# A four-layer graph network on one core: the node phase behind layer 1 with its sums on ScalarE, interleaved groups, loads alone on SyncE, and the bias as bf16 parts

## The chip, the cores and the metric

The program runs on one core of a Trainium2 chip. The metric is the device time of one execution in microseconds; the kernel before took 10536.11 us (median of 3 runs, 10534.25 to 10547.55). All times below that carry a position ("at 5831.18 us") are counted from the start of the profiled execution's span.

## The reference, cut to what matters

There are 12500 nodes with 128 features and 200000 edges, and four layers of message passing. Layer 1 sums messages by the edge's source, adds the sum's positive part to the features, and layer 2 begins with a normalisation and a linear map of those features:

```python
# layer 1 (L1)
h = x @ W_lin + b_lin
msg = h[col] + (edge_attr @ W_edge + b_edge)
return relu(segment_sum(msg, row))
# layer 2 (L2), its first step on nodes; pw, pb are the map and its bias
messages = (h[src] @ pw + pb) * W
# the normalisation ahead of a layer
def _layernorm(x, axis=-1, eps=1e-05):
    m = jnp.mean(x, axis=axis, keepdims=True)
    v = jnp.var(x, axis=axis, keepdims=True)
    return (x - m) / jnp.sqrt(v + eps)
```

## The kernel before, in words

The program is a row of phases, each its own block of instructions for the five engines, with a barrier of all engines behind it: a front phase, an edge phase for layer 0, a node phase, a scatter phase (layer 1's edges), **the node phase behind layer 1** (`node_phase(nc, k, a, 1, 2)`, called post = 1, pre = 2), the edge phase of layer 2, and so on. Only this one node phase is changed, beside a few small instructions of the front phase.

The features X stay in SBUF for the whole program: 98 columns of 128 nodes, in NG = 14 groups of GT = 7. For each group of the changed phase:

- SyncE loads seven partial sums (`SUMS`) that the scatter phase left in HBM (`by_src`), 448 KB each, into one of two buffers `part` (`load`), and stores the finished table rows, 448 KB, to `tab2` (`store`), in one program order: after two loads ahead, it alternates load(g + 2) and store(g).
- VectorE adds the seven sums and adds their positive part to X (`finish`: one add over 2688 columns, then four operations over 896), takes the mean, subtracts it (`center`: cen), sums the squares that ScalarE makes (`deviation`), divides by the deviation (`norm`: h), adds h to X, and for the group before it adds the bias `pb` to the product that stands in PSUM and so writes the table rows (`table`).
- ScalarE squares cen (one activation of 896 columns), takes the square root, and copies the transposed h from PSUM (`transposed`, hT).
- TensorE transposes h (seven 128 by 128 into psA) and multiplies hT by `pw` (seven fp32 products into one of two buffers psC).

Each engine takes its instructions in the order in which the code issues them. `ch.link` makes VectorE wait until its own last instruction is complete; `ch.step` doesn't. The front phase also splits a bias of layer 2 (`fb`) into three bf16 parts on three partitions; a matmul of those parts with ones adds the bias in PSUM (used in layer 2's edge phase, not here, before the change).

Of the kernel before, what the change touches and what calls it, by code (L numbers as in the profile page):

```python
# [116 lines left out]
def front_phase(nc, k, a):  # L117
# [9 lines left out]
    with Phase(nc, "front") as ph:  # L127
# [28 lines left out]
        fb, fb_sum = ph.sb("fb", [3, 4 * D]), ph.sb("fb_sum", [3, 4 * D])  # L156
        fb_part, pick = ph.sb("fb_part", [3, 4 * D], BF), ph.sb("pick", [P, 3])
# [37 lines left out]
            (k.pw[:, :], a["L2_gnn_pw"]), (k.pb[:, :], a["L2_gnn_pb"].to_broadcast([P, D])),  # L195
# [6 lines left out]
        ] + [(fb[:, j * D:(j + 1) * D], a["L2_gnn_fb2"].to_broadcast([3, D])) for j in range(4)]  # L202
# [89 lines left out]
        def _(v):  # L292
# [145 lines left out]
            def prepare():  # L438
# [17 lines left out]
                ch.step(v.tensor_copy(k.fb2[:, :], fb_sum[:, :]))  # L456
# [125 lines left out]
def node_phase(nc, k, a, post, pre):  # L582
# [10 lines left out]
    with Phase(nc, f"n{post}{pre}") as ph:  # L593
# [50 lines left out]
        def _(sp):  # L644
            ph.give_credits(sp)

            def load(g):
# [5 lines left out]
                if post == 1:  # L653
                    if g >= 2:
                        sp.wait_ge(rows_used, g - 1)
                    for t in range(SUMS):
                        sp.dma_start(part[q][:, t, :, :], nodes(k.by_src[t][0:P * NT, :])[:, group(g), :]).then_inc(part_in[q], 16)

            def store(g):
# [8 lines left out]
                elif pre == 2:  # L668
                    sp.dma_start(nodes(k.tab2)[:, group(g), :], tab[q][:, :, :]).then_inc(tab_out[q], 16)
# [4 lines left out]
            load(0)  # L674
            load(1)
            for g in range(NG):
                if g + 2 < NG:
                    load(g + 2)
                store(g)
# [38 lines left out]
        def _(v):  # L718
# [26 lines left out]
            def finish(g):  # L745
# [17 lines left out]
                elif post == 1:  # L763
                    pt = part[q]
                    v.wait_ge(part_in[q], (g // 2 + 1) * (16 * SUMS))
                    ch.link(v.tensor_tensor(pt[:, 0:3, :, :], pt[:, 0:3, :, :], pt[:, 3:6, :, :], ALU.add))
                    ch.step(v.tensor_tensor(y[:, :, :], pt[:, 0, :, :], pt[:, 1, :, :], ALU.add))
                    v.tensor_tensor(y2[:, :, :], pt[:, 2, :, :], pt[:, 6, :, :], ALU.add).then_inc(rows_used, 1)
                    v.wait_ge(dve_step, ch.base + ch.n)
                    v.wait_ge(rows_used, g + 1)  # L770
# [88 lines left out]
        def _(act):  # L859
# [47 lines left out]
            if post == 0:  # L907
                weights(0)
# [1056 lines left out]
```

## Time and profile before

| | |
|---|---|
| Median of 3 runs | 10536.11 us |
| Profiled execution, whole time | 10540.08 us |
| Its span | 10538.3 us |
| VectorE busy in the span | 5845.6 us (55%) |
| ScalarE busy | 2255.3 us (21%) |
| GpSimd busy | 7717.3 us (73%) |
| Changed phase: first load issued | at 5820.51 us |
| Changed phase: next phase's first load issued | at 6063.01 us |

The span runs from the first to the last instruction of the trace. An engine's share of busy time is an average over phases with different limits: GpSimd, the busiest over the whole, does nothing in the changed phase. Shares of one phase are therefore read from that phase's own rows.

### The profile page before, as it was taken

What the parts mean: (1) busy time and instruction counts of PE and PEld (TensorE: products, weight loads), DVE (VectorE), ACT (ScalarE), POOL (GpSimd) and SP (SyncE); (2) the same over time, 40 slices, a digit from 0 to 9 for tenths busy, and PEclk for the clock granted to TensorE, in tenths of its full rate; (3) what the DMA queues carried; (4) which work ended last, traced back from release to release, by engine and by line L of the source; (5) the groups of instructions that cost most, each with busy time, mean ns of one, the idle gap of its engine ahead of it and who ended that gap; (6) DMA issues with size and microseconds to landing.
All of it is one profiled execution on the core that took longest, in us unless ns stands there. A gap on an engine that the chain in (4) does not pass through costs nothing. (4 is left out here: it accounts for less than half of the span.)

```text
span 10538.3 us, 101524 instructions
## 1 busy us (share of the span) xinstructions
PE 5441.3 (52%) x26343; PEld 4445.3 (42%) x26343; DVE 5845.6 (55%) x14795; ACT 2255.3 (21%) x4309; POOL 7717.3 (73%) x6982
## 2 busy tenths in 40 slices
PE   6056656554475555555551276667676433333330
PEld 5056656553364444444441243434343333333330
DVE  8078777776564444444441745554554354545555
ACT  2011111112343333333331133333322200000003
POOL 3477777776688888888888077777777677777775
PEclk7577777776555555555555556665656655555555
DMA  9655555554465555555554533434343244444442
GB/s 320 273 191 199 192 191 192 191 175 128 106 110 88 89 89 89 89 88 88 88 88 36 197 119 123 129 121 131 121 129 92 66 113 120 113 120 113 120 113 85
DMA packets 600450, 1376.60 MB, mean 131 GB/s; under 512 B 172454, under 2 KB 429323, under 8 KB 548851
## 3 DMA queue, kind: packets, MB, share of 16 engines
q0 software_dynamic: 400176, 461.91, 24.7%
q1 hardware_dynamic: 191850, 805.43, 21.6%
q10 hardware_dynamic: 8064, 105.98, 2.5%
q14 instruction: 318, 2.60, 0.1%
q8 instruction: 42, 0.69, 0.0%
HBM read 737.57 MB, written 635.23 MB: 130 GB/s over the span
## 5 line engine op out<-in xcount | busy, mean ns | idle before, releaser
L1158 POOL DMA_INDIRECT e_row<-tab,e_sidx x3136 | 2987.9, 953 | 1226.6 <-issue 955.1
L1540 POOL DMA_INDIRECT by_src<-e_sums,e_to x1568 | 2488.2, 1587 | 522.8 <-issue 373.7
L1158 POOL DMA_INDIRECT e_row<-tab0s,e_sidx x1568 | 1507.6, 962 | 486.4 <-issue 477.6
L1203 DVE SCALAR_TENSOR_TENSOR e_row<-e_row,e_kb 128x132 f32<-128x132 f32 (+1 forms) x4536 | 1621.3, 357 | 162.5 <-DVE e_row L1203 0.2
L1409 PE MATMUL e_scp<-wet,e_eft 16*128 16x4 f32 x3136 | 677.5, 349 | 1289.2 <-DMA e_eft<-in_edge_attr_T 1289.2
L1700 PE MATMUL e_sps<-e_f,e_same 128*128 128x128 f32 x3136 | 769.4, 427 | 1110.4 <-issue 1067.9
L1379 PE MATMUL e_eT<-ident,e_row 128*128 128x128 f32 x3136 | 706.8, 311 | 1029.8 <-DMA e_row<-tab0s,e_sidx 619.1
L1409 PEld LDWEIGHTS e_scp<-wet,e_eft 16*128 16x128 f32 x3136 | 672.8, 327 | 1294.1 <-issue 671.2
L1700 PEld LDWEIGHTS e_sps<-e_f,e_same 128*128 128x128 f32 x3136 | 706.9, 330 | 1151.5 <-issue 1094.2
L985 DVE SCALAR_TENSOR_TENSOR e_f<-e_f,e_kb 128x132 f32<-128x132 f32 x3018 | 1077.9, 357 | 109.3
L1379 PEld LDWEIGHTS e_eT<-ident,e_row 128*128 128x128 f32 x3136 | 545.5, 218 | 1033.6 <-issue 934.7
L1612 DVE TENSOR_TENSOR e_dup<-e_same,before 128x512 f32<-128x512 f32 x385 | 264.6, 687 | 1163.7 <-ACT e_same L1652 1160.9
L1685 PE MATMUL e_vps<-we,e_attr 65*128 65x128 f32 x3136 | 804.3, 437 | 0.0
L1685 PEld LDWEIGHTS e_vps<-we,e_attr 65*128 65x128 f32 x3136 | 689.8, 324 | 169.5 <-issue 110.5
L1649 ACT ACTIVATE e_same<-e_bps,e_scol 128x128 f32<-128x128 f32 x1568 | 447.7, 369 | 1355.5 <-POOLq L1539 1110.8
L1436 PE MATMUL e_wps<-fw,e_u 128*128 128x128 f32 x3136 | 686.5, 387 | 0.0
L1380 PE MATMUL e_eT<-ident,e_f 128*128 128x128 f32 x3136 | 669.5, 299 | 0.0
L1436 PEld LDWEIGHTS e_wps<-fw,e_u 128*128 128x128 f32 x3136 | 587.2, 280 | 143.3 <-issue 143.3
L1419 PE MATMUL e_zps<-e_rbf,fw 51*128 51x512 f32 x784 | 573.3, 861 | 29.4 <-ACT e_rbf L1317 29.4
L1328 ACT ACTIVATE e_rT<-e_eT 128x512 f32<-128x512 f32 x392 | 234.1, 597 | 1459.9 <-PE e_eT L1380 1449.4
L1380 PEld LDWEIGHTS e_eT<-ident,e_f 128*128 128x128 f32 x3136 | 541.2, 216 | 0.0
L1331 ACT ACTIVATE e_wx<-e_df 128x112 f32<-128x112 f32 x112 | 30.0, 268 | 2276.9 <-DVE e_df L1258 2276.9
(309 smaller groups left out, 7709.7 us busy)
## 6 DMA issues: line engine op xcount, KB each, us to landing
rows<-e_row SPq DMA_DIRECT2D x110, 1904.0 KB
e_f<-spread SPq DMA_DIRECT2D x112, 1848.0 KB, 7.7
spread<-zero_rows ACTq DMA_DIRECT2D x56, 1848.0 KB
rows<-e_row SPq DMA_DIRECT2D x55, 1792.0 KB, 6.7
e_attr<-in_edge_attr_T SPq DMA_DIRECT2D x56, 896.0 KB, 11.3
e_row<-tab,e_sidx POOLq DMA_INDIRECT x3136, 2.5
by_src<-zero_rows SPq DMA_DIRECT2D x98, 480.0 KB
n_part<-by_src SPq DMA_DIRECT2D x98, 448.0 KB, 6.3
```

What stands on the lines that cost most here:

```text
L985: self.ch.link(self.v.scalar_tensor_tensor(out=self.F[:, j, :], in0=prev, scalar=self.kb[:, j:j + 1], in1=self.F[:, j, :], op0=ALU.mult, o ...
L1158: pool.indirect_dma_start(R[q][:, j, 0:GC], None, table, bass.IndirectOffsetOnAxis(ap=sidx[q][:, j:j + 1], axis=0)).then_inc(tail_in[j // ...
L1203: ch.link(v.scalar_tensor_tensor(out=rq[:, j, 0:SUM], in0=prev, scalar=kb[q][:, j:j + 1], in1=rq[:, j, 0:SUM], op0=ALU.mult, op1=ALU.add))
L1379: pe.matmul(o, R[q][:, 4 * b + j, 0:D], k.ident[:, :], start=True, stop=False)
L1380: mm = pe.matmul(o, F[z][:, 4 * b + j, 0:D], k.ident[:, :], start=False, stop=True)
L1409: mm = pe.matmul(scp[z][:, j * HEADS:(j + 1) * HEADS], eft[z][:, j * P:(j + 1) * P], k.wet[:, :], start=True, stop=True)
L1419: pe.matmul(ring(zps, q * NB + b), k.fw1[lo:lo + 51, :], rbf[q % 2][lo:lo + 51, at:at + 512], start=True, stop=True).then_inc(z_ready, 1)
L1436: mm = pe.matmul(ring(wps, q * NB + b, j), u[:, (4 * b + j) * P:(4 * b + j + 1) * P], k.fw2[:, :], start=False, stop=(j == 3))
L1540: pool.indirect_dma_start(k.by_src[j % SUMS], bass.IndirectOffsetOnAxis(ap=to[q][:, j:j + 1], axis=0), sums[q][:, j, :], None, compute_op= ...
L1649: a1 = act.activation(same[z][:, j, :], bps[z][:, j * P:(j + 1) * P], ACT.Square, bias=scol[:, 4 * b + j:4 * b + j + 1], scale=-1.0)
L1685: mm = pe.matmul(vps[z][:, j * P:(j + 1) * P], attr[w][0:65, (4 * b + j) * P:(4 * b + j + 1) * P], k.we[0:65, :], start=True, stop=True)
L1700: mm = pe.matmul(sps[z][:, j * D:(j + 1) * D], same[z][:, j, :], F[w][:, 4 * b + j, 0:D], start=True, stop=True)
```

## The change

It has five parts, all for the one phase.

1. Sums on ScalarE. The mean's sum and the variance's sum no longer are VectorE reductions over 896 columns. ScalarE runs seven activations over 128 columns each (a copy of X, the square of cen) that also write the sum of their output along the row (`accum_out`). The 14 activations per group, 196 in all, each have a second, small instruction behind them in the compiled program, which reads the accumulator. The scaling by 1/128 and the constant 1e-5 move into the square root's scale and bias, and VectorE's instruction for them goes.
2. Interleaving. VectorE runs in turn total(g + 1), features(g - 1), centre(g); ScalarE runs mean(g + 1), variance(g), send(g - 2), transposed(g - 1).
3. Loads alone on SyncE, with three `part` buffers; the table rows are stored by a DMA that ScalarE issues.
4. The bias `pb` is a third matmul operand: TensorE starts each group's psC with two bf16 matmuls of three partitions (512 and 384 columns), the fp32 products add to it, and ScalarE copies psC to the table buffer. VectorE's add of the bias goes.
5. Front phase: `fb` and `pb` are both split there, on 2 x 128 = 256 columns instead of `fb` repeated on 512; each is repeated four times only in its last copy. Three small loads fewer.

The diff, cut to its core:

```diff
-        fb, fb_sum = ph.sb("fb", [3, 4 * D]), ph.sb("fb_sum", [3, 4 * D])
-        fb_part, pick = ph.sb("fb_part", [3, 4 * D], BF), ph.sb("pick", [P, 3])
+        fb, fb_sum = ph.sb("fb", [3, 2 * D]), ph.sb("fb_sum", [3, 2 * D])
+        fb_part, pick = ph.sb("fb_part", [3, 2 * D], BF), ph.sb("pick", [P, 3])
...
-                ch.step(v.tensor_copy(k.fb2[:, :], fb_sum[:, :]))
+                for n, parts in enumerate((k.fb2, k.pb3)):
+                    ch.step(v.tensor_copy(parts[:, :].rearrange("p (j c) -> p j c", c=D), bc_mid(fb_sum[:, n * D:(n + 1) * D], 4)))
...
-            part = [ph.sb(f"part{q}", [P, SUMS, GT, D]) for q in range(2)]
+            part = [ph.sb(f"part{q}", [P, SUMS, GT, D]) for q in range(3)]
             y2 = ph.sb("y2", N3)
-            part_in = [ph.sem(f"part_in{q}") for q in range(2)]
+            xsum, xvar, eps = [ph.sb(f"xsum{q}", [P, GT]) for q in range(2)], ph.sb("xvar", [P, GT]), ph.sb("eps", [P, 1])
+            copied = ph.sb("copied", N3)
+            x_ready, xsum_ready = ph.sem("x_ready"), ph.sem("xsum_ready")
+            part_in = [ph.sem(f"part_in{q}") for q in range(3)]
...
-                    if g >= 2:
-                        sp.wait_ge(rows_used, g - 1)
+                    if g >= 3:
+                        sp.wait_ge(rows_used, g - 2)
                     for t in range(SUMS):
-                        sp.dma_start(part[q][:, t, :, :], nodes(k.by_src[t][0:P * NT, :])[:, group(g), :]).then_inc(part_in[q], 16)
+                        sp.dma_start(part[g % 3][:, t, :, :], nodes(k.by_src[t][0:P * NT, :])[:, group(g), :]).then_inc(part_in[g % 3], 16)
...
+            if post == 1:
+                for g in range(NG):
+                    load(g)
...
+            if post == 1:
+                def total(g):
+
+                    xg, pt = k.X[:, group(g), :], part[g % 3]
+                    v.wait_ge(part_in[g % 3], (g // 3 + 1) * (16 * SUMS))
+                    ch.link(v.tensor_tensor(pt[:, 0:3, :, :], pt[:, 0:3, :, :], pt[:, 3:6, :, :], ALU.add))
+                    ch.step(v.tensor_tensor(y[:, :, :], pt[:, 0, :, :], pt[:, 1, :, :], ALU.add))
+                    v.tensor_tensor(y2[:, :, :], pt[:, 2, :, :], pt[:, 6, :, :], ALU.add).then_inc(rows_used, 1)
+                    v.wait_ge(dve_step, ch.base + ch.n)
+                    v.wait_ge(rows_used, g + 1)
+                    ch.link(v.tensor_tensor(y[:, :, :], y[:, :, :], y2[:, :, :], ALU.add))
+                    v.scalar_tensor_tensor(out=xg, in0=y[:, :, :], scalar=0.0, in1=xg, op0=ALU.max, op1=ALU.add).then_inc(x_ready, 1)
+
+                def centre(g):
+                    xg = k.X[:, group(g), :]
+                    v.wait_ge(xsum_ready, g + 1)
+                    ch.link(v.tensor_scalar(m7[:, :], xsum[g % 2][:, :], 1.0 / D, None, ALU.mult))
+                    v.tensor_tensor(cen[:, :, :], xg, bc_last(m7[:, :], D), ALU.subtract).then_inc(cen_ready, 1)
+
+                def features(g):
+                    xg, q = k.X[:, group(g), :], g % 2
+                    v.wait_ge(std_ready, g + 1)
+                    ch.link(v.reciprocal(r7[:, :], v7[:, :]))
+                    if g >= 2:
+                        v.wait_ge(hT_ps, g - 1)
+                    v.scalar_tensor_tensor(out=h[q][:, :, :], in0=cen[:, :, :], scalar=0.0, in1=bc_last(r7[:, :], D),
+                                           op0=ALU.max, op1=ALU.mult).then_inc(h_ready, 1)
                     v.wait_ge(h_ready, g + 1)
                     ch.link(v.tensor_tensor(xg, xg, h[q][:, :, :], ALU.add))
 
-            def table(g):
-
-                v.wait_ge(tab_ps, g + 1)
-                if g >= 2:
-                    v.wait_ge(tab_out[g % 2], g // 2 * 16)
-                v.tensor_tensor(tab[g % 2][:, :, :], psC[g % 2][:, 0:GT * D].rearrange("p (t c) -> p t c", c=D),
-                                bc_mid(k.pb[:, :], GT), ALU.add).then_inc(tab_ready, 1)
+                ch.step(v.memset(eps[:, :], EPS))
+                total(0)
+                for g in range(NG):
+                    if g + 1 < NG:
+                        total(g + 1)
+                    if g >= 1:
+                        features(g - 1)
+                    centre(g)
+                features(NG - 1)
+                return
...
+                def mean(g):
+                    act.wait_ge(x_ready, g + 1)
+                    if g >= 1:
+                        act.wait_ge(xsum_ready, g)
+                    for t in range(GT):
+                        last = act.activation(copied[:, t, :], k.X[:, g * GT + t, :], ACT.Copy, accum_out=xsum[g % 2][:, t:t + 1])
+                    last.then_inc(xsum_ready, 1)
+
+                def variance(g):
+                    act.wait_ge(cen_ready, g + 1)
+                    for t in range(GT):
+                        last = act.activation(sq[:, t, :], cen[:, t, :], ACT.Square, accum_out=xvar[:, t:t + 1])
+                    last.then_inc(sq_ready, 1)
+                    act.wait_ge(sq_ready, g + 1)
+                    act.activation(v7[:, :], xvar[:, :], ACT.Sqrt, bias=eps[:, 0:1], scale=1.0 / D).then_inc(std_ready, 1)
+
+                def send(g):
+                    table(g)
+                    act.wait_ge(tab_ready, g + 1)
+                    act.dma_start(nodes(k.tab2)[:, group(g), :], tab[g % 2][:, :, :]).then_inc(tab_out[g % 2], 16)
+
+                mean(0)
+                for g in range(NG):
+                    if g + 1 < NG:
+                        mean(g + 1)
+                    variance(g)
+                    if g >= 2:
+                        send(g - 2)
+                    if g >= 1:
+                        transposed(g - 1)
+                send(NG - 2)
+                transposed(NG - 1)
+                send(NG - 1)
...
+                if pre == 2:
+                    pe.matmul(psC[g % NPC][:, 0:512], k.ones_bf[:, :], k.pb3[:, :], start=True, stop=False)
+                    pe.matmul(psC[g % NPC][:, 512:GT * P], k.ones_bf[:, :], k.pb3[:, 0:GT * P - 512], start=True, stop=False)
                 for t in range(GT):
-                    last = pe.matmul(psC[g % NPC][:, t * ST:t * ST + NC], hT[:, t * P:(t + 1) * P], w[:, 0:NC], start=True, stop=True)
+                    last = pe.matmul(psC[g % NPC][:, t * ST:t * ST + NC], hT[:, t * P:(t + 1) * P], w[:, 0:NC], start=(pre != 2), stop=(pre != 2 or t in (3, GT - 1)))
```

On VectorE, one turn of the phase stands in the program before as follows (n_part to n_tab are this phase's buffers, X the features; the size is the output's):

```order
L766 TENSOR_TENSOR n_part<-n_part 128x2688
L767 TENSOR_TENSOR n_y<-n_part 128x896
L768 TENSOR_TENSOR n_y<-n_part 128x896
L771 TENSOR_TENSOR n_y<-n_y 128x896
L772 SCALAR_TENSOR_TENSOR X<-n_y,X 128x896
L781 TENSOR_REDUCE n_s<-X 128x7
L782 TENSOR_SCALAR n_m<-n_s 128x7
L783 TENSOR_TENSOR n_cen<-X,n_m 128x896
L788 TENSOR_REDUCE n_s<-n_sq 128x7
L789 TENSOR_SCALAR n_v<-n_s 128x7
L800 RECIPROCAL n_r<-n_v 128x7
L803 SCALAR_TENSOR_TENSOR n_h<-n_cen,n_r 128x896
L808 TENSOR_TENSOR X<-X,n_h 128x896
L815 TENSOR_TENSOR n_tab<-n_psC,pb 128x896
```

And one turn on VectorE in the changed program (in it L807 to L813 belong to group g + 1, L824 to L830 to g - 1, L818 and L819 to g):

```order
L807 TENSOR_TENSOR n_part<-n_part 128x2688
L808 TENSOR_TENSOR n_y<-n_part 128x896
L809 TENSOR_TENSOR n_y<-n_part 128x896
L812 TENSOR_TENSOR n_y<-n_y 128x896
L813 SCALAR_TENSOR_TENSOR X<-n_y,X 128x896
L824 RECIPROCAL n_r<-n_v 128x7
L827 SCALAR_TENSOR_TENSOR n_h<-n_cen,n_r 128x896
L830 TENSOR_TENSOR X<-X,n_h 128x896
L818 TENSOR_SCALAR n_m<-n_xsum 128x7
L819 TENSOR_TENSOR n_cen<-X,n_m 128x896
```

Four instructions are gone from the turn: both reductions, the small one for the variance, and the add of the bias.

On ScalarE two turns before read:

```order
L873 ACTIVATE n_sq<-n_cen 128x896
L875 ACTIVATE n_v<-n_v 128x7
L879 ACTIVATE n_hT<-n_psA 128x896
L873 ACTIVATE n_sq<-n_cen 128x896
L875 ACTIVATE n_v<-n_v 128x7
L879 ACTIVATE n_hT<-n_psA 128x896
```

and one turn in the changed program, here from the middle of the phase:

```order
L935 ACTIVATE n_copied,n_xsum<-X 128x128 x7
L941 ACTIVATE n_sq,n_xvar<-n_cen 128x128 x7
L944 ACTIVATE n_v<-n_xvar,n_eps 128x7
L911 ACTIVATE n_tab<-n_psC 128x896
L949 DMA tab<-n_tab 128x896
L900 ACTIVATE n_hT<-n_psA 128x896
```

The one square of 896 columns has become fourteen activations of 128, and the table copy and its store are new to this engine.

## Rows read from the trace of the kernel before

**Rows 1.** The page's first line: the span.

```profile
span 10538.3 us, 101524 instructions
```

**Rows 2.** Timeline of VectorE, one turn: start us, us, engine, line, operation.

```profile
5925.74 2.95 DVE L766 TENSOR_TENSOR n_part<-n_part 128x2688 f32<-128x2688 f32 x1
...
5933.17 1.09 DVE L781 TENSOR_REDUCE n_s<-X 128x7 f32<-128x896 f32 x1
5934.29 0.17 DVE L782 TENSOR_SCALAR n_m<-n_s 128x7 f32<-128x7 f32 x1
5934.49 1.09 DVE L783 TENSOR_TENSOR n_cen<-X,n_m 128x896 f32<-128x896 f32 x1
5936.60 1.08 DVE L788 TENSOR_REDUCE n_s<-n_sq 128x7 f32<-128x896 f32 x1 [1.01 <-ACT n_sq L873]
...
5938.16 0.20 DVE L800 RECIPROCAL n_r<-n_v 128x7 f32<-128x7 f32 x1 [0.27 <-ACT n_v L875]
5938.40 1.09 DVE L803 SCALAR_TENSOR_TENSOR n_h<-n_cen,n_r 128x896 f32<-128x896 f32 x1
5939.52 1.09 DVE L808 TENSOR_TENSOR X<-X,n_h 128x896 f32<-128x896 f32 x1
5940.65 1.09 DVE L815 TENSOR_TENSOR n_tab<-n_psC,pb 128x896 f32<-128x896 f32 x1
5941.66 2.95 DVE L766 TENSOR_TENSOR n_part<-n_part 128x2688 f32<-128x2688 f32 x1
```

**Rows 3.** Groups by line, 5815 to 6064 us: busy, mean ns, idle before.

```profile
L964 PE MATMUL n_psC<-pw,n_hT 128*128 128x128 f32 x196 | 47.0, 432 | 14.1 <-ACT n_hT L879 14.1
L958 PE MATMUL n_psA<-ident,n_h 128*128 128x128 f32 x98 | 24.6, 428 | 342.9 <-DVE n_h L803 342.9
L879 ACT ACTIVATE n_hT<-n_psA 128x896 f32<-128x896 f32 x14 | 12.8, 917 | 44.9 <-PE n_psA L958 44.9
L875 ACT ACTIVATE n_v<-n_v 128x7 f32<-128x7 f32 x14 | 2.9, 208 | 19.0 <-DVE n_v L789 19.0
```

**Rows 4.** Timeline, the phase's start: loads, and VectorE's first two turns.

```profile
5820.51 19.24 SPq L657 DMA_DIRECT2D n_part<-by_src  x21
5831.18 2.96 DVE L766 TENSOR_TENSOR n_part<-n_part 128x2688 f32<-128x2688 f32 x1 [202.73 <-DMA n_part<-by_src]
...
5846.11 2.96 DVE L766 TENSOR_TENSOR n_part<-n_part 128x2688 f32<-128x2688 f32 x1
```

**Rows 5.** Timeline, the phase's end and the next phase's start.

```profile
6051.00 1.76 PE L958 MATMUL n_psA<-ident,n_h 128*128 128x128 f32 x7 [9.81 <-DVE n_h L803]
...
6053.76 3.36 PE L964 MATMUL n_psC<-pw,n_hT 128*128 128x128 f32 x14 [1.01 <-ACT n_hT L879]
...
6058.27 0.32 SPq L669 DMA_DIRECT2D tab<-n_tab  x1
...
6065.60 1.01 POOL L1158 DMA_INDIRECT e_row<-tab,e_sidx  x1 [253.15 <-DMA e_sidx<-in_src]
```

**Rows 6.** SyncE's waits in the phase: us in total, times, longest.

```profile
SPq L684 <- DMA tab<-n_tab: 2.1, 1, 2.1
```

**Rows 7.** Stretches: length, engines' busy time, TensorE's granted clock, DMA share, GB/s.

```profile
5821.00:5831.00 10.00, 0.00 (x0) 0.00 (x0) 0.00 (x0) 0.00 (x0) 0.00 (x0) 0.50 0.96 362
5831.00:5839.00 8.00, 0.00 (x0) 0.00 (x0) 7.61 (x6) 0.00 (x0) 0.00 (x0) 0.50 1.03 394
...
5926.80:5936.30 9.50, 2.94 (x14) 2.64 (x13) 8.51 (x8) 0.68 (x1) 0.00 (x0) 0.50 1.01 376
```

**Rows 8.** Timeline of ScalarE in the last phase: seven activations of 128 columns.

```profile
10441.53 2.15 ACT L903 ACTIVATE n3None_scaled<-n3None_cen,n3None_r 128x128 f32<-128x128 f32 x7 [0.27 <-DVE n3None_r L821]
```

**Rows 9.** Timeline of TensorE in layer 2's edge phase: three-partition bias matmul.

```profile
6107.33 0.60 PE L1434 MATMUL e_wps<-fb,ones_bf 3*128 3x512 bf16 x1
```

**Rows 10.** Timeline of VectorE in the front phase: the split of `fb`.

```profile
190.12 0.48 DVE L451 MEMSET front_fb_sum<- 3x512 f32 x1
...
194.97 0.74 DVE L454 SCALAR_TENSOR_TENSOR front_fb_sum<-front_fb_part,front_pick,front_fb_sum 3x512 f32<-3x512 bf16 x1
195.74 0.68 DVE L455 TENSOR_TENSOR front_fb<-front_fb,front_fb_part 3x512 f32<-3x512 f32 x1
196.45 0.41 DVE L456 CAST fb<-front_fb_sum 3x512 bf16<-3x512 f32 x1
196.79 1.07 DVE L349 TENSOR_REDUCE front_s<-X 128x7 f32<-128x896 f32 x1
```

More of the change, by code:

```diff
@@ L194, in front_phase @@
             (k.fw2[:, :], a["L2_gnn_fw2"]),
-            (k.pw[:, :], a["L2_gnn_pw"]), (k.pb[:, :], a["L2_gnn_pb"].to_broadcast([P, D])),
+            (k.pw[:, :], a["L2_gnn_pw"]),
             (k.mw1[:, :], a["L2_gnn_mw1"]), (k.mb1[:, :], a["L2_gnn_mb1"].rearrange("o c -> c o")),
@@ L201, in front_phase @@
             (k.lnb[:, :], a["L3_gnn_ln_bias"].to_broadcast([P, D])),
-        ] + [(fb[:, j * D:(j + 1) * D], a["L2_gnn_fb2"].to_broadcast([3, D])) for j in range(4)]
+        ] + [(fb[:, j * D:(j + 1) * D], a[n].to_broadcast([3, D])) for j, n in enumerate(("L2_gnn_fb2", "L2_gnn_pb"))]
         def group(g):
@@ L667, in store @@
                     sp.dma_start(nodes(k.tab1)[:, group(g), :], tab[q][:, :, :]).then_inc(tab_out[q], 16)
-                elif pre == 2:
-                    sp.dma_start(nodes(k.tab2)[:, group(g), :], tab[q][:, :, :]).then_inc(tab_out[q], 16)
                 elif pre == 3:
@@ L672, in store @@
                     sp.dma_start(nodes(k.ar_tab)[:, group(g), :], tab[q][:, :, 132:136]).then_inc(tab_out[q], 16)
[L674 to L679, printed above, removed]
+            if post == 1:
+                for g in range(NG):
+                    load(g)
+            else:
+                load(0)
+                load(1)
+                for g in range(NG):
+                    if g + 2 < NG:
+                        load(g + 2)
+                    store(g)
             if pre is None:
@@ L762, in finish @@
                     ch.link(v.scalar_tensor_tensor(out=xg, in0=y[:, :, :], scalar=0.0, in1=xg, op0=ALU.max, op1=ALU.add))
[L763 to L770, printed above, removed]
-                    ch.link(v.tensor_tensor(y[:, :, :], y[:, :, :], y2[:, :, :], ALU.add))
-                    ch.link(v.scalar_tensor_tensor(out=xg, in0=y[:, :, :], scalar=0.0, in1=xg, op0=ALU.max, op1=ALU.add))
                 elif post == 2:
@@ L804, in norm @@
                                        op0=ALU.max, op1=ALU.mult).then_inc(h_ready, 1)
-                if pre == 2:
+            if post == 1:
[22 more added lines that the diff above has]
+                                           op0=ALU.max, op1=ALU.mult).then_inc(h_ready, 1)
@@ L852, in _ @@
                 norm(g)
-                if pre == 2 and g >= 1:
-                    table(g - 1)
-            if pre == 2:
-                table(NG - 1)
         @block.scalar
@@ L886, in table @@
                     act.wait_ge(tab_out[q], g // 2 * 16 * stores)
-                    act.wait_ge(sent[q], g // 2 * 16 * GT)
+                    if SPREAD:
+                        act.wait_ge(sent[q], g // 2 * 16 * GT)
                 pc = psC[g % NPC][:, 0:GT * ST].rearrange("p (t c) -> p t c", c=ST)[:, :, 0:NC]
@@ L905, in _ @@
                 return
+            if post == 1:
+                def mean(g):
[17 more added lines that the diff above has]
+                mean(0)
+                for g in range(NG):
+                    if g + 1 < NG:
[8 more added lines that the diff above has]
+                send(NG - 1)
+                return
             if post == 0:
@@ L917, in _ @@
                 transposed(g)
-                if pre != 2:
-                    table(g)
+                table(g)
         @block.tensor
@@ L1875, in gnn_program @@
         k.fw1, k.fw2, k.fb2 = sb("fw1", [115, D]), sb("fw2", [P, D]), sb("fb2", [3, 4 * D], BF)
-        k.pw, k.pb, k.mw1, k.mw2, k.mb2 = (sb(n, [P, D]) for n in ("pw", "pb", "mw1", "mw2", "mb2"))
+        k.pb3 = sb("pb3", [3, 4 * D], BF)
+        k.pw, k.mw1, k.mw2, k.mb2 = (sb(n, [P, D]) for n in ("pw", "mw1", "mw2", "mb2"))
         k.mb1, k.rbf_bias, k.rbf_scale = sb("mb1", [P, 1]), sb("rbf_bias", [115, 1]), sb("rbf_scale", [115, 1])
```

## The prediction

> **What bounds the kernel now.** I first took the page's span, 10538.3 us [rows 1], then looked for the place of the changed phase in the timeline: from SyncE's first load at 5820.51 us [rows 4] to its last store at 6058.27 [rows 5], about 240 us, 2.3% of the span. Only that stretch matters, since GpSimd, the busiest engine over the whole, is idle for 253.15 us up to the next phase's first gather at 6065.60 [rows 5]: nothing else runs beside this phase that could hide a gain or take it back, and a barrier stands at either end.
>
> Inside, the timeline of one turn says who bounds it. VectorE starts L766 at 5925.74 and again at 5941.66 us: 15.92 us per group, and its only idle times are 1.01 us ahead of L788 (waiting for ScalarE's square) and 0.27 us ahead of L800 (for the square root) [rows 2]. TensorE waits 9.81 us a turn for VectorE's h [rows 5] (the 342.9 us in [rows 3] also hold the time ahead of the phase), ScalarE 44.9 us in all for TensorE's transposes [rows 3]. The DMA moved a whole turn's bytes (seven loads and a store, 8 x 448 KB = 3.67 MB) in 9.50 us at a share of 1.01 [rows 7] and then idled until the next turn. So VectorE sets the turn, the DMA is second at 9.5 of 15.92 us.
>
> **VectorE's new turn.** I subtract slots, each the difference of two starts in [rows 2], so that the overhead between instructions is in it.
> - The sum for the mean, L781: 5933.17 to 5934.29, 1.12 us.
> - Behind cen (L783) the wait for the square goes: the slot was 5934.49 to 5936.60, 2.11 us. In the new order the next group's first add follows without a wait, as L766 does behind L815 (5940.65 to 5941.66, 1.01 us): 1.10 us less.
> - The sum for the variance, its small instruction and the wait for the root, L788 to L800: 5936.60 to 5938.16, 1.56 us.
> - The add of the bias, L815: 1.01 us.
>
> Sum 4.79; the new turn is 15.92 - 4.79 = 11.13 us: total 7.4, features 2.5, centre 1.3. This holds only if nobody else needs longer than 11.13 us, which is the next step.
>
> **ScalarE's new turn.** Per group: fourteen small activations, each with its accumulator read; the root, 0.21 us [rows 3] with some 0.1 us of hand-over; the table copy, like the hT copy, 0.92 us, about 0.1 us until its semaphore is seen, and the issue of the store, 0.32 us as on SyncE [rows 5], together 1.35; the hT copy with its hand-over 0.95. That is 14 p + 2.6 us, where p is the price of an activation with its read. No row shows an accumulator read. Seven activations of 128 columns with a scale from SBUF took 2.15 us, 0.31 us each back to back [rows 8]: the low end of p, since the reads could be hidden (below that only by the missing scale operand). The high end takes the read as a whole small activation like L875, 0.208 us [rows 3], with about 0.08 us for lost overlap: 0.6 us. I take 0.41, nearer to the low end, because a read handles one number per partition, less than L875's seven: 8.3 us with the other 2.6 added, and even the high end gives 11.0, still under 11.13. The order also fits: variance, send and hT copy end 2.9 + 0.3 + 1.35 + 0.95 = 5.5 us behind cen, and the next mean is only asked for after 7.4 us (the length of total). p may rise to 0.61 before VectorE waits.
>
> The same activation without the scale operand can be priced from the Trainium skill, "ScalarE: Activation LUTs", section "What ACT_TABLE_LOAD costs": 186 ns + 0.833 ns per column, 93 ns more for each pointer operand, and 93 ns of overlap back to back. By that the row's activation, which has a pointer, would be 0.29 us against the 0.31 measured, and the new ones 0.20 without their reads; the ScalarE turn would then be lower by about 1.5 us, and the tail below by about 1.5.
>
> **TensorE.** Two bias matmuls: 0.60 us for 512 columns [rows 9], about 0.45 for 384, so 1.05; the seven transposes 1.76 and the products 3.36 [rows 5]. 6.2 us of a turn of 11.13: hidden in the middle, exposed in the tail.
>
> **DMA.** A turn's 3.67 MB took 9.50 us [rows 7], against 11.13. Loads go out up to three groups ahead, so each has some 26 us to land. The store moves to another queue. I leave the sum as it is.
>
> **The start.** Group 0 lands as before: VectorE starts at 5831.18 [rows 4]; by 5831 3.62 MB had moved (362 GB/s x 10 us), so the first 3.21 MB landed in order and not spread over all 21 loads. total(0) ends at 5838.6. Group 1 needs 3.62 + 3.21 = 6.83 MB; by 5839 it is 3.62 + 8 x 0.394 = 6.77 [rows 7], so it lands at about 5839.2. total(1) to 5846.6, centre(0) to 5847.9. Then twelve turns of 11.13: cen of group 12 stands at 5847.9 + 133.6 = 5981.5.
>
> **The tail,** where the distance between groups now costs. variance(12) 3.2 (seven activations and the root) to 5984.7; features(12) and centre(13) 3.8 to 5988.5; variance(13) to 5991.7. Meanwhile ScalarE did send(10) and the copy of hT(11) by 5987.0, TensorE group 11's product by 5991.4. send(11) ends at 5993.1; the copy of hT(12) waits for its transposes (5991.4 + 1.76) and ends at 5994.2; product of group 12 (1.05 + 3.36) 5998.7; transposes of group 13 6000.4, their copy 6001.4, the product 6005.8, the table copy and issue 6007.2, and the landing another 2.1 us, which SyncE now waits [rows 6]: 6009.3. Before, the same moment was 6058.27 + 0.32 + 2.1 = 6060.7 [rows 5, 6]. The phase gains **51.4 us**: 14 x 4.79 = 67 from shorter turns, less some 16 for the tail and the first load.
>
> **The front phase.** The split ran on VectorE from 190.12 to 196.79 us, with the next group's work directly behind it [rows 10]. At half the columns three of each kind save about 2.0 us together (0.74 us for L454 at 512 columns, some 0.17 of that fixed), the memset 0.2; the second cast costs 0.41. That is 1.8 us less on VectorE, or nothing if the clearing DMAs bound the phase behind it; I take 0.9. The three small loads fewer aren't waited for.
>
> **Sum.** 51.4 + 0.9 = 52.3 us. The profiled execution took 10540.1, so 10487.8; the median of the runs shown is 4.0 lower, 10536.1, so **10484 us**, 0.50% faster. A measurement of this kernel can tell about 0.2% (21 us) from no change.
>
> **Rivals.**
> - *ScalarE becomes the bound.* Speaks for it: the unseen read, and a queue in order in which the store's issue and two waits on TensorE stand. Against: p has to pass 0.61 us, above my high end. The turn would be 14 p + 2.6; with p = 0.75 it is 13.1, twelve turns x 2.0 = 24 and about 5 in the tail: 10512, still some gain. 8%.
> - *The DMA becomes the bound.* For: 85% of the new turn is already transfer time, and the store now competes from a second queue instead of standing between loads. Against: 376 to 394 GB/s over whole stretches [rows 7], 330 would do. At 300 GB/s a turn is 12.2 us: 12 x 1.1 = 13 us lost, 10497. 7%. The Trainium skill, "DMA: Bandwidth & Descriptors", says in its rules that spreading DMAs over several issuing engines only saves issue time, as they interleave on the same 16 DMA engines; by that the second queue neither adds nor takes bandwidth, and the 9.50 us stand.
> - *Slower.* One mechanism: the accumulator read makes each activation wait for an empty pipeline, so that p is about 1.0. The gain is used up where 12 x (14 p + 2.6 - 11.13) + 14 x (p - 0.41) = 52, at p = 0.88, 2.8 times the row; at p = 1.0 it gives 10536 + 22 = 10558. Nothing in the profile shows such a stop; 2%.
> - *The gain doesn't arrive*: layer 2's edge phase has to wait for something else. Against: GpSimd waited 253.15 us for this phase's end and then starts with a load of indices [rows 5]. 10536. 3%.
> - The forecast, 10477 to 10491: 80%.
>
> **Range and chances.** The low end takes the front phase's whole 1.8 us, the cheap activation and a median a few us lower: 10474. The high end covers p = 0.6 (10487), the DMA rival and most of ScalarE's: 10508. Faster by over 0.2% needs less than 10515: the forecast, nearly all of the first two rivals, 0.93. Within 0.2%: 0.045. Slower: 0.025.
>
> **What would show it.** In the changed profile: L807 to L807 on VectorE 11.1 us apart with no idle ahead of L824 and L818; fourteen activations L935 and L941 at 5.7 us a turn (4.3 to 8.4); L807 never waiting for a DMA after group 1; last store issued near 6007 and layer 2's first gather near 6014 (less the front's gain); the split of `fb` 4.9 us instead of 6.7. The prediction is wrong if a turn is set by ScalarE's activations or by `part` landing late, or if the tail behind the last cen is far from 28 us.

## The result and the profile after

The changed kernel takes 10482.82 us (median of 5 runs, 10477.78 to 10494.63) against 10536.11 (median of 5): the ratio is 0.995, 95% interval 0.9937 to 0.9964. Run again beside the experiments it took 10476.83 against 10537.06, ratio 0.9943 (0.9929 to 0.9956). Forecast were 10484 us and a gain of 52.3; measured are 53.3 and 60.2 in the two sets.

The page of the changed kernel begins:

```profile
span 10492.8 us, 101939 instructions
```

One turn on VectorE in the changed phase, the same view as [rows 2]:

```profile
5926.45 2.95 DVE L807 TENSOR_TENSOR n_part<-n_part 128x2688 f32<-128x2688 f32 x1
...
5932.76 1.09 DVE L813 SCALAR_TENSOR_TENSOR X<-n_y,X 128x896 f32<-128x896 f32 x1
5933.77 0.19 DVE L824 RECIPROCAL n_r<-n_v 128x7 f32<-128x7 f32 x1
5933.99 1.09 DVE L827 SCALAR_TENSOR_TENSOR n_h<-n_cen,n_r 128x896 f32<-128x896 f32 x1
5935.12 1.09 DVE L830 TENSOR_TENSOR X<-X,n_h 128x896 f32<-128x896 f32 x1
5936.24 0.17 DVE L818 TENSOR_SCALAR n_m<-n_xsum 128x7 f32<-128x7 f32 x1
5936.45 1.09 DVE L819 TENSOR_TENSOR n_cen<-X,n_m 128x896 f32<-128x896 f32 x1
5937.46 2.95 DVE L807 TENSOR_TENSOR n_part<-n_part 128x2688 f32<-128x2688 f32 x1
```

From L807 to L807 are 11.01 us (15.92 before), and no row of the turn has an idle time in brackets: VectorE is full. What ScalarE does beside it (timeline of ScalarE, same turn) shows the instruction that no row of before had:

```profile
5926.56 0.31 ACT L941 ACTIVATE n_sq<-n_cen 128x128 f32<-128x128 f32 x1 [1.54 <-DVE n_cen L819]
5926.78 0.19 ACT L941 ACTIVATION_READ_ACCUMULATOR n_sq<-n_cen 128x1 f32 x1
5926.87 0.29 ACT L941 ACTIVATE n_sq<-n_cen 128x128 f32<-128x128 f32 x1
5927.07 0.19 ACT L941 ACTIVATION_READ_ACCUMULATOR n_sq<-n_cen 128x1 f32 x1
5927.16 0.29 ACT L941 ACTIVATE n_sq<-n_cen 128x128 f32<-128x128 f32 x1
...
5928.76 0.30 ACT L944 ACTIVATE n_v<-n_xvar,n_eps 128x7 f32<-128x7 f32 x1
5928.96 0.90 ACT L911 ACTIVATE n_tab<-n_psC 128x896 f32<-128x896 f32 x1
5929.89 0.33 ACTq L949 DMA_DIRECT2D tab<-n_tab  x1
5930.26 0.92 ACT L900 ACTIVATE n_hT<-n_psA 128x896 f32<-128x896 f32 x1 [0.40 <-ACT n_tab L911]
```

An activation starts 0.20 us ahead of its read and the next one 0.09 us behind that: the rows overlap, and the pair costs 0.293 us, although the two durations add up to 0.48. ScalarE had waited 1.54 us for cen: it has slack.

The phase's start and end, which answer to [rows 4] and [rows 5]:

```profile
5822.29 123.58 SPq L661 DMA_DIRECT2D n_part<-by_src  x98
...
6001.86 0.33 ACTq L949 DMA_DIRECT2D tab<-n_tab  x1
...
6006.22 1.75 SPq L1130 DMA_DIRECT2D e_sidx<-in_src  x4
...
6008.86 1.01 POOL L1218 DMA_INDIRECT e_row<-tab,e_sidx  x1 [194.58 <-DMA e_sidx<-in_src]
```

I measure the phase from SyncE's first load to the next phase's first load: 6006.22 - 5822.29 = 183.9 us, where before it was 6063.01 - 5820.51 = 242.5. GpSimd's wait for it fell from 253.15 to 194.58 us [rows 5]: the gain of 58.6 arrives at the next phase in full. Over some five turns the DMA share and rate, in the view of [rows 7], were:

```profile
5870.37:5926.45 56.08, 27.37 (x118) 21.82 (x116) 54.53 (x52) 31.68 (x155) 0.00 (x0) 0.60 0.95 366
```

A DMA share of 0.95, VectorE busy 54.53 of 56.08 us, ScalarE 31.68, TensorE 27.37. This share is a mean over two parts: up to 5893.4 us the loads still filled the three buffers, at 403 to 410 GB/s and a share of 1.02 to 1.03; in the five turns behind that it was 325 to 347 GB/s and 0.88 to 0.92, as the loads then waited for a free buffer. VectorE waited for them only at the start (11.0 us in two waits, of which 10.5 for group 0).

### The profile page after: what moved, and what is told of

Same layout as the page of the kernel before. It is cut to its first block and busy times, and to the rows that moved or that the text cites. A ratio compares the mean times of both kernels' runs of the same rounds, so it can differ in the third digit from the quotient of the medians.

```text
span 10492.8 us, 101939 instructions
## 1 busy us (share of the span) xinstructions
PE 5403.0 (51%) x26371; PEld 4423.8 (42%) x26371; DVE 5796.7 (55%) x14741; ACT 2315.6 (22%) x4701; POOL 7737.0 (74%) x6982
## 5 line engine op out<-in xcount | busy, mean ns | idle before, releaser
L1479 PE MATMUL e_zps<-e_rbf,fw 51*128 51x512 f32 x784 | 550.7, 830 | 29.2 <-ACT e_rbf L1377 29.2
```

What stands on the lines that cost most here:

```text
L1479: pe.matmul(ring(zps, q * NB + b), k.fw1[lo:lo + 51, :], rbf[q % 2][lo:lo + 51, at:at + 512], start=True, stop=True).then_inc(z_ready, 1)
```

## The experiments

All whole times are medians, and each is compared with the kernel before run on the same chip. The phase's own length comes from one profiled execution each; it is the sharper measure, since the whole scatters by 10 us and more, though two executions of the changed kernel still differ in it by 2.8 us (below).

**The changed kernel again, and the front phase alone.** The second is the kernel before with this edit only:

```diff
-        fb, fb_sum = ph.sb("fb", [3, 4 * D]), ph.sb("fb_sum", [3, 4 * D])
+        fb, fb_sum = ph.sb("fb", [3, 2 * D]), ph.sb("fb_sum", [3, 2 * D])
...
-                ch.step(v.tensor_copy(k.fb2[:, :], fb_sum[:, :]))
+                for n, parts in enumerate((k.fb2, k.pb3)):
+                    ch.step(v.tensor_copy(parts[:, :].rearrange("p (j c) -> p j c", c=D), bc_mid(fb_sum[:, n * D:(n + 1) * D], 4)))
```

> The changed kernel once more, beside the others. The question is how much of the gap between the changed phase's own gain (58.6 us from first load to the next phase's first load, 242.5 to 183.9) and the medians' difference (53.3) is noise. Theory: the profiled executions differ by a GpSimd whose gathers take 956 instead of 953 ns on average, so outside the phase there is only scatter; this run gives about 10483 us, 0.5% under the kernel before, and a changed phase of 184 us within 0.5. Rival: something outside the phase became slower through the change, by some 8 us; then the sum of the other phases is again longer than before by that much and the gain stays near 45 to 53 us in every pair.

> The kernel before, with only the front phase's part of the change: fb and pb split on 256 columns, both copied four times (the parts of pb are made and not used). The first load of the edge phase behind the front moved from 278.31 to 275.47 us in the changed kernel, 2.8 us where 0.9 was forecast. Theory: VectorE's shorter split moves everything behind it, so the same 2.8 us (2 to 3) show here at that place, the node phase behind layer 1 stays at 242.5 us, and the whole is 10533 us, not told from no change. Rival: the earlier start is scatter of the clearing DMAs, and the place stays at 278.

Again: 10476.83 us, phase 186.8. Front alone: 10540.19 against 10537.06, ratio 1.0002 (0.9993 to 1.0011), phase 242.2, and the next phase's first load at 275.93 us, as in the changed kernel (275.47 and 275.73) and not at 278.31. In all thirteen profiled executions with the shorter split that load went out at 274.9 to 276.2 us. So the front's 2.4 to 2.8 us are real at that place, and far too small to be seen in the whole; the expected 10533 us were not. The rival of a loss elsewhere is not borne out: in this set the medians differ by 60.2, the phase by 55.7 and the front by 2.6. The first profiled execution of the changed kernel (10494.6 us) was simply the longest of its five runs; its 3136 gathers of the later edge phases took 956 ns on average against 953 in the kernel before and in the second execution, which is 9 us of scatter that has nothing to do with the phase.

The two executions of the same kernel differ by 2.8 us in the phase (183.9 and 186.8), all in the tail. The stretch from 14 to 20 us behind cen of group 12 and the last product of the phase, in the first and in the second (the view of [rows 7], and TensorE's timeline):

```profile
5995.59:6001.59 6.00, 4.08 (x27) 3.28 (x25) 0.00 (x0) 2.51 (x3) 0.00 (x0) 0.90 0.19 76
...
5999.05 1.83 PE L1024 MATMUL n_psC<-pw,n_hT 128*128 128x128 f32 x14
```

```profile
5983.97:5989.97 6.00, 4.99 (x22) 3.86 (x22) 0.00 (x0) 1.83 (x2) 0.00 (x0) 0.50 0.19 76
...
5988.94 3.36 PE L1024 MATMUL n_psC<-pw,n_hT 128*128 128x128 f32 x14
```

The granted clock was 0.90 of 2.4 GHz in one and 0.50, the level of 1.2 GHz, in the other; the last product took 1.83 us in one and 3.36 in the other. In the tail TensorE is on the chain, so its clock counts. In the turns before it doesn't: over ten turns of the first execution the granted clock went from 0.50 to 0.69, and each took 11.0 us.

**Sums on VectorE, all else as changed.** ScalarE makes the square in one activation again, behind the other work of its turn (not shown).

```diff
                 def centre(g):
                     xg = k.X[:, group(g), :]
-                    v.wait_ge(xsum_ready, g + 1)
-                    ch.link(v.tensor_scalar(m7[:, :], xsum[g % 2][:, :], 1.0 / D, None, ALU.mult))
+                    ch.link(v.tensor_reduce(out=s7[:, :], in_=xg, op=ALU.add, axis=AX.X))
+                    ch.link(v.tensor_scalar(m7[:, :], s7[:, :], 1.0 / D, None, ALU.mult))
...
+                    v.wait_ge(sq_ready, g + 1)
+                    v.tensor_reduce(out=xvar[:, :], in_=sq[:, :, :], op=ALU.add, axis=AX.X).then_inc(var_ready, 1)
                     v.wait_ge(std_ready, g + 1)
```

> The changed kernel with both sums back on VectorE as reductions over 896 columns, the square again one activation, everything else (interleaving, store from ScalarE, bias matmuls) as changed. Theory (VectorE's work sets the turn): the turn grows from 11.01 by two reductions of 1.12 and a visible root of about 0.4 to 13.7 us; the tail loses ScalarE's fourteen small activations but gains the two reductions, about equal; phase 184 + 13 x 2.7 = about 219 us, whole about 10518. Rival (interleaving is what paid, the sums only changed engine): the turn stays under 12 and the phase under 198 us.

Turn 13.70 us, phase 216.4, whole 10507.34 against 10537.06 (0.9973, 0.9963 to 0.9983). The turn is the theory's; the phase is 2.6 us under its estimate, the whole 11 us. The rival falls. With interleaving in place, about 30 us of the gain are the sums' move; the other half stays without it.

**Bias on VectorE, all else as changed.**

```diff
+                    v.tensor_tensor(tab[g % 2][:, :, :], psC[g % 2][:, 0:GT * D].rearrange("p (t c) -> p t c", c=D),
+                                    bc_mid(k.pb[:, :], GT), ALU.add).then_inc(tab_ready, 1)
...
-                    pe.matmul(psC[g % NPC][:, 0:512], k.ones_bf[:, :], k.pb3[:, :], start=True, stop=False)
-                    pe.matmul(psC[g % NPC][:, 512:GT * P], k.ones_bf[:, :], k.pb3[:, 0:GT * P - 512], start=True, stop=False)
```

> The changed kernel with the bias added on VectorE again (one operation over 896 columns per group, no bias matmuls, no table copy on ScalarE), all else as changed. Theory: the turn is VectorE's, so 11.01 + 1.01 = 12.0 us; the tail is shorter by two bias matmul pairs of 0.85 to 1.05 and about the same otherwise; phase 184 + 12 x 1.0 + 0 to 1 = about 196 us, whole about 10495. Rival: TensorE's two extra matmuls already cost as much as they save on VectorE; then the phase stays within 3 us of 184.

Turn 12.01 us, phase 198.8, whole 10492.53 (0.9957, 0.9942 to 0.9972). The turn is as expected; the phase is 2.8 us longer than the estimate. One cause that the estimate left out stands in the tail: VectorE's add of group 11's bias comes ahead of h of group 12 in its program and waits 6.85 us there for TensorE's product (at 5990.90 us). The rival falls: TensorE's extra matmuls cost nothing in the turns.

**No interleaving.** VectorE takes one group at a time, and ScalarE's order follows it (not shown):

```diff
-                total(0)
-                for g in range(NG):
-                    if g + 1 < NG:
-                        total(g + 1)
-                    if g >= 1:
-                        features(g - 1)
-                    centre(g)
-                features(NG - 1)
+                for g in range(NG):
+                    total(g)
+                    centre(g)
+                    features(g)
```

> The changed kernel without the interleaving: sums on ScalarE, bias matmuls, loads and store as changed, but VectorE runs total(g), centre(g), features(g) of one group in a row, and ScalarE mean(g), variance(g), send(g-1), transposed(g). Theory: VectorE then stands still for the seven activations of the mean (7 x 0.293 = 2.05 us and hand-over) and for those of the variance with the root (2.5 us): 11.0 + 2.2 + 2.5 = 15.8 us per group, as long as the 15.92 before; phase about 10.6 + 14 x 15.8 + 10 = 242 us, whole 10535: moving work off VectorE alone gains nothing. Rival (VectorE's busy time decides, waits are short): a turn near 12 to 13 us and a phase of about 200.

Turn 15.96 us, phase 245.9, whole 10548.49 against 10544.20 (1.0005, 0.9995 to 1.0014): no gain at all (the phase is 3.9 us longer than expected), with the same work on every engine as in the changed kernel. VectorE's rows in one turn show where it went:

```profile
5930.78 1.09 DVE L813 SCALAR_TENSOR_TENSOR X<-n_y,X 128x896 f32<-128x896 f32 x1
5934.09 0.17 DVE L818 TENSOR_SCALAR n_m<-n_xsum 128x7 f32<-128x7 f32 x1 [2.22 <-ACT n_copied L931]
5934.29 1.09 DVE L819 TENSOR_TENSOR n_cen<-X,n_m 128x896 f32<-128x896 f32 x1
5937.93 0.20 DVE L824 RECIPROCAL n_r<-n_v 128x7 f32<-128x7 f32 x1 [2.55 <-ACT n_v L940]
```

VectorE is busy for 10.88 us of this turn, where it was 14.22 us of the turn before the change: 3.3 us less to do. But it stands for 2.22 + 2.55 = 4.77 us, where it stood for 1.01 + 0.27 = 1.28 [rows 2]: 3.5 us more. (The 4.79 us that the prediction took off the turn are work and those 1.28 us of waiting together.) The bias, moved as well, takes 1.0 us off a turn, as the run before this one shows; so without interleaving the sums' move lost about as much as that gained. The reverse doesn't hold: interleaving and the bias's move without the sums' gave 13.70 us a turn. Moving the sums needs the interleaving, the interleaving doesn't need the sums' move.

**ScalarE's slack.** Each mean's seven activations run four times; the extra outputs are read by nothing.

```diff
+                    for n in range(3):
+                        for t in range(GT):
+                            act.activation(spare[n][:, t, :], k.X[:, g * GT + t, :], ACT.Copy, accum_out=spare_sum[n][:, t:t + 1])
```

> The changed kernel with the seven activations of each mean run four times (three times into spare buffers that nothing reads), 21 more activations with their reads per group, 6.2 us at 0.293 each. Theory: ScalarE's turn is 14 x 0.293 + 2.5 = 6.6 us now and becomes 12.8; it passes VectorE's 11.01 and sets the turn at about 12.8 to 13, phase about 184 + 12 x 1.8 + 2 x 6 at start and end = 210 to 218 us. A rival with no slack on ScalarE (its small activations already delay VectorE through the order of its queue) expects the full 6.2 us in each of the 14 turns: 87 us more, 270.

Turn 12.68 us, phase 208.5, whole 10515.34 (one run). 86 us of added work on ScalarE lengthened the phase by 22 to 25: the slack in a turn is 11.01 - 6.7 = 4.3 us, and above it ScalarE sets the turn at 14 p + 2.6 and 21 p for the extra ones, 12.86 us with p = 0.293. VectorE now waits for ScalarE's root:

```profile
5928.53 0.20 DVE L825 RECIPROCAL n_r<-n_v 128x7 f32<-128x7 f32 x1 [1.57 <-ACT n_v L948]
```

That the same sum gives this turn within 0.2 us supports the threshold of the first rival (p = 0.61), which was not reached.

**Two buffers.**

```diff
-            part = [ph.sb(f"part{q}", [P, SUMS, GT, D]) for q in range(3)]
+            part = [ph.sb(f"part{q}", [P, SUMS, GT, D]) for q in range(2)]
...
-                    if g >= 3:
-                        sp.wait_ge(rows_used, g - 2)
+                    if g >= 2:
+                        sp.wait_ge(rows_used, g - 1)
```

> The changed kernel with two part buffers instead of three, loads still alone on SyncE. Theory: load(g+2) goes out 5.1 us into total(g), and total(g+2) begins 22.0 us after total(g) began: 16.9 us are left for 10 us of transfer, so no turn is longer; only the start may lose up to 1 us; phase 184 to 185 us: the third buffer buys nothing here. Rival: with 85% of the turn being transfer time the margin of the third buffer is needed, and VectorE shows waits for the DMA ahead of L807 in most turns, phase 190 us or more.

Turn 11.01, phase 183.3, whole 10482.22 against 10544.20 (0.9942, 0.9926 to 0.9959): the third buffer buys nothing measurable here.

**The store on SyncE, at three places in its program.** ScalarE only copies the table; three buffers stay. This is the first of three runs; the second has store(g - 1) in the place of store(g), the third store(g - 2), with the stores left over behind the loop:

```diff
-                for g in range(NG):
-                    load(g)
+                for g in range(3):
+                    load(g)
+                for g in range(NG):
+                    if g + 3 < NG:
+                        load(g + 3)
+                    store(g)
...
-                    act.wait_ge(tab_ready, g + 1)
-                    act.dma_start(nodes(k.tab2)[:, group(g), :], tab[g % 2][:, :, :]).then_inc(tab_out[g % 2], 16)
```

> The changed kernel with the store of the table rows back on SyncE, in the old order load(g+3), store(g), three buffers kept; ScalarE no longer issues it. Theory: the store of group g can only go out when ScalarE has copied its table, two turns behind, and load(g+4) stands behind it on SyncE; the load then goes out about 3.3 us into the turn g+3 and needs about 10 us to land against 7.7 left, so VectorE waits some 2 to 3 us a turn for the sums: turn 13 to 14, phase about 210 to 220 us. Rival: the queue makes no difference, since the loads are far enough ahead: phase 183 to 185.

> As the run with the store on SyncE (turn 26.05 us, VectorE waiting 15 us a turn for its sums), but SyncE's order is load(g+3), store(g-1) instead of load(g+3), store(g). Theory: what cost there was only the place in SyncE's program: store(g) waits for a table that ScalarE copies after variance(g+2), that is after total(g+3), and load(g+4) stood behind it, issued about 3 us after total(g+4) could have begun. With the store one group later in the order the load goes out a whole turn earlier and lands in time: turn 11.0, phase 184 to 188 us. Rival: it is the shared queue of loads and stores that is slow; then the turn stays well above 12 us.

> The store on SyncE once more, now load(g+3), store(g-2). With the right index: the first add of group h can begin at the end of centre(h-2), E(h-2); ScalarE copies the table of group k at E(k+2) + 3.3 us. In the order load(g+3), store(g), load(h) stands behind store(h-4) and goes out at E(h-2) + 3.3, too late by 3.3 plus some 11 of transfer: 15 us a turn, as measured. One group later it is E(h-3) + 3.3, 7.7 us ahead, against some 10 to 11 of transfer: about 3 us a turn (20 us in all were measured). Theory: two groups later leaves 18.7 us and hides the load; turn 11.0, no waits for the DMA after group 1, phase 184 to 188 us. Rival (loads and stores in one queue cost something besides the order): waits ahead of the first add remain, phase above 190.

With store(g): turn 26.05 us, phase 331.6, whole 10631.81 (1.0084, 1.0067 to 1.0101), slower than the kernel before. With store(g - 1): phase 202.8, whole 10498.62 (0.9960, 0.9947 to 0.9973). With store(g - 2): turn 11.02, phase 182.1, whole 10477.13 (0.9948, 0.9932 to 0.9965). VectorE's first add in the first of them, and in the second:

```profile
5906.46 2.96 DVE L813 TENSOR_TENSOR n_part<-n_part 128x2688 f32<-128x2688 f32 x1 [14.86 <-DMA n_part<-by_src]
...
5932.51 2.96 DVE L813 TENSOR_TENSOR n_part<-n_part 128x2688 f32<-128x2688 f32 x1 [14.95 <-DMA n_part<-by_src]
```

```profile
5894.06 2.96 DVE L815 TENSOR_TENSOR n_part<-n_part 128x2688 f32<-128x2688 f32 x1 [0.40 <-DMA n_part<-by_src]
...
5908.72 2.96 DVE L815 TENSOR_TENSOR n_part<-n_part 128x2688 f32<-128x2688 f32 x1 [3.56 <-DMA n_part<-by_src]
```

My first expectation named the right mechanism and miscounted by one turn (2 to 3 us of waiting instead of 15), and the second then repeated the error from the other side: it expected no wait where 20 us in all were left beyond the start. Counted correctly, all three fit. ScalarE copies group k's table 3.3 us behind the end of centre(k + 2), and total(h) can begin at the end of centre(h - 2). A load that stands behind store(h - 4) is 3.3 us late before it starts; behind store(h - 5) it has 7.7 us, for a transfer that takes 11 to 12 until it has landed (from the load's issue at 5921.27 to VectorE's add at 5932.51 in the first run, 5897.38 to 5908.72 in the second); behind store(h - 6) it has 18.7. In the second run the missing 4 us show only every second turn (waits of 3.63, 0.40, 3.56, 0.22, 4.73, 0, 3.85, 0 and 3.65 us, 20.0 in all): a group that waits also delays the next one, whose load has then nearly or wholly landed. The third expectation's "about 3 us a turn" left this out. What the change needed was a load order free of a store that waits two turns, and not a second queue: the store can stay on SyncE if it stands two groups later, where the phase was the 182.1 us above and VectorE waited for no load behind group 1.

**A step further: cen on ScalarE, and X + h on GpSimd.** The first edit, and what the second adds to it:

```diff
-                    ch.link(v.tensor_scalar(m7[:, :], xsum[g % 2][:, :], 1.0 / D, None, ALU.mult))
-                    v.tensor_tensor(cen[:, :, :], xg, bc_last(m7[:, :], D), ALU.subtract).then_inc(cen_ready, 1)
+                    v.tensor_scalar(neg[g % 2][:, :], xsum[g % 2][:, :], -1.0 / D, None, ALU.mult).then_inc(m_ready, 1)
...
+                    act.wait_ge(m_ready, g + 1)
+                    for t in range(GT):
+                        last = act.activation(cen[:, t, :], k.X[:, g * GT + t, :], ACT.Identity, bias=neg[g % 2][:, t:t + 1])
+                    last.then_inc(cen_ready, 1)
```

```diff
-                    ch.link(v.tensor_tensor(xg, xg, h[q][:, :, :], ALU.add))
...
+                    pool.tensor_tensor(k.X[:, group(g), :], k.X[:, group(g), :], h[g % 2][:, :, :], ALU.add).then_inc(xh_done, 1)
```

> A step beyond the changed kernel: cen = X - mean is made on ScalarE (seven activations of 128 columns with the negative mean as bias), VectorE keeps only the scaling of the mean. Theory (VectorE sets the turn while ScalarE has slack): VectorE 11.01 - 1.12 = 9.9 us, ScalarE 6.6 + 7 x 0.31 = 8.8, DMA 9.5: turn 9.9 to 10.0, the tail longer by twice 2.2 - 1.1; phase 184 - 12 x 1.1 + 2 = 171 to 175 us, whole about 0.1% under the changed kernel. Rival: at 9.9 against 9.5 us of transfer the DMA becomes the bound, VectorE waits for the sums in most turns, phase 178 or more.

> The run before with X + h moved to the idle GpSimd as well. Theory: VectorE would need 8.8 us, ScalarE 8.8, so the DMA with 9.5 us a turn is next and shows as VectorE's waits ahead of its first add: turn 9.4 to 9.8, phase 167 to 172 us. No row shows a GpSimd add of 896 columns; it is off the chain as long as it takes less than a turn. Rival: GpSimd's operation slows VectorE's own (both read SBUF), its adds take longer than 1.09 us, and the turn stays at 10 or goes up.

cen on ScalarE: turn 9.88 us as expected, phase 176.0 (171 to 175 expected), whole 10469.12 against 10537.79 (0.9934, 0.9921 to 0.9948), the shortest of all. It beats the kernel before; against the changed kernel the two intervals overlap, and only the phase (176.0 against 183.9 and 186.8) tells them apart. VectorE waited for the DMA 11.7 us in all, 10.8 of it at the start, so even at 9.88 us a turn the transfers are not the bound.

With X + h on GpSimd as well: turn 10.67, phase 180.2, whole 10488.20 (0.9956, 0.9940 to 0.9971). The theory (9.4 to 9.8 us a turn, phase 167 to 172) missed, and its rival came true: VectorE lost an operation and its turn became longer. The two rows of the same moment, GpSimd's first:

```profile
5905.90 2.09 POOL L716 TENSOR_TENSOR X<-X,n_h 128x896 f32<-128x896 f32 x1 [8.58 <-DVE n_h L834]
```

```profile
5905.93 4.87 DVE L813 TENSOR_TENSOR n_part<-n_part 128x2688 f32<-128x2688 f32 x1
```

VectorE's wide add, 2.95 us in every other run and in this one's turns without a GpSimd add beside it, took 4.86 to 4.87 in eleven turns, 1.92 more, about what was left of GpSimd's 2.09, as if it had stood until GpSimd was done. The turn adds up: 9.88 less the moved add's slot of 1.12 and plus 1.92 is 10.68. The Trainium skill, "SBUF — State Buffer", section "SBUF: two separate sides", says that VectorE and GpSimd share a pair of ports as an exclusive lock: a VectorE operation with two SBUF inputs competes for it with a GpSimd operation that reads SBUF, the one that starts first keeps it to its end, and the other blocks fully. The trace agrees: GpSimd's add started 0.03 us ahead, and VectorE's took longer by 1.92 us.

## Why the prediction was right, point by point

- *VectorE's turn.* 11.13 forecast, 11.01 measured. The slots subtracted were right; the 0.12 us is that the add to X (L813) is no longer linked, so that its slot is 1.01 us wide (5932.76 to 5933.77) where I had left it at 1.13.
- *ScalarE's turn.* The term p was mis-sized: 0.41 us taken, 0.293 measured, under the low end of 0.31, since the reads overlap with both neighbours and the activation alone takes 0.20 us where the one with a scale operand [rows 8] took 0.31. ScalarE's turn, 14 p + 2.6, is 6.7 us instead of 8.3. The sentence that priced the activation at 0.20 us by the Trainium skill, "ScalarE: Activation LUTs", section "What ACT_TABLE_LOAD costs", is borne out: from activation to read are 0.20 us, the read's own 0.09 come on top.
- *The start.* VectorE's first two turns began 7.89 us apart (8.0 forecast), 0.47 of it waiting for group 1's sums.
- *The tail.* From cen of group 12 (end 5981.6, forecast 5981.5) to the last store's issue 20.3 us, 23.3 in the second execution, against 25.4; by the prediction's own sign, 28 us to the landing, the tail is some 5 and 2 us short. That cen stands where it was forecast is partly chance: the phase began 1.8 us later in this execution, and counted from its first load cen of group 12 came 1.7 us earlier than forecast. Of the 2.1 us of the second execution, 0.85 is p, in variance(12) alone: the copy of hT(11) ended 4.65 us behind cen instead of 5.5. variance(13) is not exposed, as TensorE's product of group 11 ended together with it (5978.87 and about 5978.8 us in the second execution). Some 0.6 is the three bias pairs: 0.85 us each from the first one's start to the product's (5974.66 to 5975.51), since the two overlap, where the sum had 1.05. Some 0.5 is that the transposes start ahead of the modelled end of the product before them. The other 3.0 us of the first execution are TensorE's clock: the sum had priced TensorE by rows at 0.50.
- *The phase.* 51.4 us forecast, 58.6 and 55.7 measured. The 7.2 us are 1.7 up to cen of group 12 (twelve times the turn's 0.12, and 0.2 at the start), 5.1 in the tail, which holds all that p did, and 0.4 behind the last store's issue, whose cause is open. The 4.3 of the second execution are 1.9, 2.1 and 0.4.
- *The front.* I took half of VectorE's 1.8 us; the split took 4.80 instead of 6.67 us, all of it came through, and 0.5 to 1 us more of unknown cause. Mis-sized: 0.9 against 2.4 to 2.8.
- *The rivals.* ScalarE as the bound needs p over 0.61: not reached, and the four-fold mean shows what ScalarE's turn looks like above it. The DMA as the bound: not reached at 11.01 nor at 9.88 us, since loads three groups ahead used the idle time. Slower through the read: p = 0.88 was needed. The gain swallowed downstream: GpSimd started 58.5 us earlier, counted from the phase's first load.

The whole came out 1 us from the forecast in the first set and 7 in the second; that closeness owes something to scatter, as the phase gained 4 to 7 us more than forecast.

## What to carry to other kernels

When work is moved off the engine that sets the turn, count what that engine then waits for: here 3.3 us less work became 3.5 us more waiting until other groups' work filled the gap. Interleaving moves each result later by whole turns, so every instruction that waits for such a result must stand behind what does not depend on it, on its own queue too: the same store cost 148 us, 19 or nothing by its place among the loads. The price of interleaving is the chain of the last groups, some 20 to 25 us here, in which the speed of engines that idle in the turns counts too.

## What the hardware showed unexpectedly

- A ScalarE activation with a sum output is two rows; 128 columns cost 0.293 us a pair back to back, where the rows read 0.29 and 0.19.
- A GpSimd addition of 128 x 896 fp32 took 2.09 us, about twice VectorE's 1.09, and lengthened a VectorE addition beside it by 1.92 us.
- The tail of one kernel ran at a granted clock of 0.90 in one execution and 0.50 in the next; this moved the phase by 2.8 us.
- A turn's 3.67 MB of loads and a store fit into 9.88 us with VectorE waiting only for the first three groups. While the buffers filled, the DMA moved 403 to 410 GB/s over whole turns, at which a turn's bytes would take 9.0 to 9.1 us (an estimate). At 11.02 us a turn, loads and stores on one queue did as well as on two.
